# A new instruction order on four engines for the expert stage of a language-model tower

## The edit

The four loops over experts are written in another order; the functions that they call, and the work of each, are the same. The loops are cut at another place of the expert, so the indices are shifted. On VectorE, `write_list` comes right behind the `one_hot` operations and two `low_h` and ahead of `count_above` and `low_w1`, and `first_nbT` (the one evacuation of the first expert that VectorE does) directly ahead of the two `low_nbT`. On TensorE, `list_piece` comes later among the `up` products of the second block, and `ffn_T` of the next expert later among the `down` products. The order, old and new, in parts:

```diff
@@ gpsimd
-for x in range(-2, E):
-    each(scatter, x, 1, 0)
-    each(gather, x + 1, 1, 0)
-    each(scatter, x, 1, 1)
-    each(gather, x + 1, 1, 1)
-    each(gather, x + 1, 1, 2)
-    each(gather, x + 1, 1, 3)
-    each(scatter, x, 1, 2)
-    each(gather, x + 2, 0, 0)
-    each(scatter, x, 1, 3)
-    each(gather, x + 2, 0, 1)
-    each(gather, x + 2, 0, 2)
-    each(gather, x + 2, 0, 3)
-    each(scatter, x + 1, 0, 0)
-    each(scatter, x + 1, 0, 1)
-    each(scatter, x + 1, 0, 2)
-    each(scatter, x + 1, 0, 3)
+for x in range(-2, E):
+    each(gather, x + 1, 0, 2)
+    each(gather, x + 1, 0, 3)
+    each(scatter, x, 0, 3)
+    each(scatter, x, 1, 0)
+    each(gather, x + 1, 1, 0)
+    each(gather, x + 1, 1, 1)
+    each(scatter, x, 1, 1)
+    each(gather, x + 1, 1, 2)
+    each(gather, x + 1, 1, 3)
+    each(scatter, x, 1, 2)
+    each(scatter, x, 1, 3)
+    each(scatter, x + 1, 0, 0)
+    each(scatter, x + 1, 0, 1)
+    each(scatter, x + 1, 0, 2)
+    each(gather, x + 2, 0, 0)
+    each(gather, x + 2, 0, 1)
@@ scalar
...
-    each(evac_nbT, x + 1, 0, 0)
-    each(round_h, x, 1, 7)
-    each(round_nbT, x + 1, 0, 0)
-    each(evac_nbT, x + 1, 0, 1)
-    each(round_nbT, x + 1, 0, 1)
-    each(round_w1, x + 2, 0)
-    each(prepare_sum, x, 1, 1)
-    each(round_w2, x + 1, 2)
-    each(prepare_sum, x, 1, 2)
-    each(prepare_sum, x, 1, 3)
-    each(gelu, x + 1, 0, 0)
...
+    each(normalise, x + 1, 0, 3)
+    each(round_h, x, 1, 7)
+    each(evac_nbT, x + 1, 0, 0)
+    each(round_nbT, x + 1, 0, 0)
+    each(evac_nbT, x + 1, 0, 1)
+    each(round_nbT, x + 1, 0, 1)
+    each(round_w2, x + 1, 1)
+    each(gelu, x + 1, 0, 0)
...
+    each(prepare_sum, x + 1, 1, 0)
+    each(round_w1, x + 2, 0)
+    each(round_h, x + 1, 0, 7)
+    each(gelu, x + 1, 1, 0)
+    each(round_w1, x + 2, 1)
...
+    each(gelu, x + 1, 1, 3)
+    each(token_part, x + 2)
+    each(prepare_sum, x + 1, 1, 2)
+    each(round_h, x + 1, 1, 3)
+    each(round_b2, x + 2)
+    each(take_list, x + 2)
+    each(gelu, x + 1, 1, 4)
@@ vector
-for x in range(-3, E):
-    each(take_digit, x + 2, 0)
-    each(finish, x, 0, 3)
...
-    each(take_digit, x + 2, 2)
-    each(count_above, x + 2, 3)
-    each(low_h, x, 1, 6)
-    if x == -1:
-        first_nbT()
-    each(low_b2, x + 1)
-    each(take_digit, x + 2, 3)
-    each(count_above, x + 2, 4)
-    each(low_h, x, 1, 7)
-    each(low_nbT, x + 1, 0, 0)
-    each(take_digit, x + 2, 4)
-    each(low_nbT, x + 1, 0, 1)
-    each(count_above, x + 2, 5)
-    each(finish, x, 1, 0)
...
-    each(place_tokens, x + 2)
-    each(low_h, x + 1, 0, 7)
-    each(find_slots, x + 2)
-    each(begin_search, x + 3)
-    each(spread_slots, x + 2)
-    each(one_hot, x + 2, 0)
-    each(one_hot, x + 2, 1)
-    each(one_hot, x + 2, 2)
-    each(one_hot, x + 2, 3)
-    each(low_h, x + 1, 1, 0)
-    each(count_above, x + 3, 0)
-    each(finish, x + 1, 0, 0)
-    each(low_w1, x + 2, 0)
-    each(finish, x + 1, 0, 1)
-    each(write_list, x + 2)
-    each(low_h, x + 1, 1, 1)
-    each(finish, x + 1, 0, 2)
+for x in range(-2, E):
+    each(low_h, x, 0, 0)
...
+    each(mark, x + 1)
+    each(low_h, x, 0, 7)
+    each(place_tokens, x + 1)
+    each(low_h, x, 1, 0)
+    each(low_h, x, 1, 1)
+    each(finish, x, 0, 0)
+    each(finish, x, 0, 1)
+    each(finish, x, 0, 2)
+    each(find_slots, x + 1)
+    each(finish, x, 0, 3)
+    each(spread_slots, x + 1)
+    each(one_hot, x + 1, 0)
+    each(one_hot, x + 1, 1)
+    each(one_hot, x + 1, 2)
+    each(one_hot, x + 1, 3)
+    each(low_h, x, 1, 2)
+    each(low_h, x, 1, 3)
+    each(begin_search, x + 2)
+    each(write_list, x + 1)
+    each(count_above, x + 2, 0)
+    each(low_h, x, 1, 4)
+    each(take_digit, x + 2, 0)
+    each(low_h, x, 1, 5)
+    each(count_above, x + 2, 1)
+    each(low_w1, x + 1, 0)
+    each(take_digit, x + 2, 1)
+    each(count_above, x + 2, 2)
+    each(low_h, x, 1, 6)
+    each(take_digit, x + 2, 2)
+    each(low_h, x, 1, 7)
+    each(count_above, x + 2, 3)
+    each(low_w1, x + 1, 1)
+    if x + 1 == 0:
+        first_nbT()
+    each(low_nbT, x + 1, 0, 0)
+    each(low_nbT, x + 1, 0, 1)
+    each(low_w2, x + 1, 0)
+    each(finish, x, 1, 0)
+    each(finish, x, 1, 1)
+    each(take_digit, x + 2, 3)
+    each(finish, x, 1, 2)
+    each(finish, x, 1, 3)
+    each(count_above, x + 2, 4)
+    each(low_b2, x + 1)
@@ tensor
-for x in range(-2, E):
-    each(up, x, 0, 0)
-    each(count_round, x + 1, 5)
-    each(up, x, 0, 1)
-    each(up, x, 0, 2)
-    each(up, x, 0, 3)
...
-    each(rank_round, x + 1)
-    each(down, x, 0, 5)
-    each(up, x, 1, 0)
-    each(up, x, 1, 1)
-    each(down, x, 0, 6)
-    each(down, x, 0, 7)
-    each(up, x, 1, 2)
-    each(list_piece, x + 1, 0)
-    each(list_piece, x + 1, 1)
-    each(list_piece, x + 1, 2)
-    each(list_piece, x + 1, 3)
-    each(up, x, 1, 3)
-    each(count_round, x + 2, 0)
-    each(up, x, 1, 4)
-    each(up, x, 1, 5)
-    each(down, x, 1, 0)
-    each(count_round, x + 2, 1)
-    each(down, x, 1, 1)
-    each(up, x, 1, 6)
-    each(down, x, 1, 2)
-    each(count_round, x + 2, 2)
-    each(up, x, 1, 7)
-    each(down, x, 1, 3)
-    each(ffn_T, x + 1, 0, 0)
-    each(count_round, x + 2, 3)
-    each(down, x, 1, 4)
-    each(ffn_T, x + 1, 0, 1)
-    each(down, x, 1, 5)
-    each(count_round, x + 2, 4)
-    each(down, x, 1, 6)
-    each(down, x, 1, 7)
+for x in range(-2, E):
+    each(up, x, 0, 6)
+    each(ffn_T, x, 1, 0)
+    each(up, x, 0, 7)
+    each(count_round, x + 1, 7)
...
+    each(rank_round, x + 1)
+    each(down, x, 0, 5)
+    each(down, x, 0, 6)
+    each(down, x, 0, 7)
+    each(up, x, 1, 2)
+    each(up, x, 1, 3)
+    each(up, x, 1, 4)
+    each(down, x, 1, 0)
+    each(list_piece, x + 1, 0)
+    each(up, x, 1, 5)
+    each(list_piece, x + 1, 1)
+    each(list_piece, x + 1, 2)
+    each(list_piece, x + 1, 3)
+    each(down, x, 1, 1)
+    each(up, x, 1, 6)
+    each(count_round, x + 2, 0)
+    each(up, x, 1, 7)
+    each(down, x, 1, 2)
+    each(count_round, x + 2, 1)
+    each(down, x, 1, 3)
+    each(down, x, 1, 4)
+    each(count_round, x + 2, 2)
+    each(ffn_T, x + 1, 0, 0)
+    each(down, x, 1, 5)
+    each(ffn_T, x + 1, 0, 1)
+    each(down, x, 1, 6)
+    each(down, x, 1, 7)
+    each(count_round, x + 2, 3)
+    each(up, x + 1, 0, 0)
+    each(up, x + 1, 0, 1)
+    each(up, x + 1, 0, 2)
+    each(count_round, x + 2, 4)
+    each(up, x + 1, 0, 3)
+    each(down, x + 1, 0, 0)
+    each(up, x + 1, 0, 4)
+    each(count_round, x + 2, 5)
+    each(down, x + 1, 0, 1)
+    each(up, x + 1, 0, 5)
+    each(count_round, x + 2, 6)
```

More of the change, by code:

```diff
@@ L745, in _ @@
             for x in range(-2, E):
[L746 to L763, removed]
+                each(gelu, x, 1, 5)
                 each(round_h, x, 1, 4)
-                each(gelu, x, 1, 5)
+                each(prepare_sum, x, 1, 3)
+                each(round_h, x, 1, 5)
+                each(gelu, x, 1, 6)
                 each(normalise, x + 1, 0, 0)
[L767 to L773, removed]
                 each(round_h, x, 1, 6)
                 each(gelu, x, 1, 7)
-                each(round_w2, x + 1, 1)
+                each(normalise, x + 1, 0, 1)
+                each(normalise, x + 1, 0, 2)
+                each(round_w2, x + 1, 0)
+                each(normalise, x + 1, 0, 3)
+                each(round_h, x, 1, 7)
                 each(evac_nbT, x + 1, 0, 0)
-                each(round_h, x, 1, 7)
                 each(round_nbT, x + 1, 0, 0)
@@ L789, in _ @@
                 each(gelu, x + 1, 0, 1)
+                each(round_w2, x + 1, 2)
                 each(round_h, x + 1, 0, 1)
-                each(round_w2, x + 1, 3)
                 each(gelu, x + 1, 0, 2)
-                each(prepare_sum, x + 1, 0, 0)
                 each(round_h, x + 1, 0, 2)
-                each(prepare_sum, x + 1, 0, 1)
                 each(gelu, x + 1, 0, 3)
                 each(normalise, x + 1, 1, 0)
+                each(round_w2, x + 1, 3)
+                each(prepare_sum, x + 1, 0, 0)
+                each(prepare_sum, x + 1, 0, 1)
+                each(normalise, x + 1, 1, 1)
                 each(round_h, x + 1, 0, 3)
-                each(prepare_sum, x + 1, 0, 2)
-                each(normalise, x + 1, 1, 1)
                 each(gelu, x + 1, 0, 4)
-                each(round_h, x + 1, 0, 4)
                 each(normalise, x + 1, 1, 2)
@@ L805, in _ @@
                 each(gelu, x + 1, 0, 5)
+                each(round_h, x + 1, 0, 4)
+                each(evac_nbT, x + 1, 1, 0)
+                each(prepare_sum, x + 1, 0, 2)
+                each(round_nbT, x + 1, 1, 0)
+                each(evac_nbT, x + 1, 1, 1)
+                each(round_h, x + 1, 0, 5)
+                each(round_nbT, x + 1, 1, 1)
+                each(gelu, x + 1, 0, 6)
                 each(prepare_sum, x + 1, 0, 3)
-                each(round_h, x + 1, 0, 5)
-                each(gelu, x + 1, 0, 6)
-                each(evac_nbT, x + 1, 1, 0)
+                each(gelu, x + 1, 0, 7)
```

(90 more changed lines are left out.)

## The program it belongs to

```python
h = tok_embedding(x)                                # 8192 tokens, width 256
h = h + attention(layernorm(h), ...)
feat = layernorm(h)                                 # input of the experts
norm = layer_norm(feat, ln_g, ln_b)
scores = norm @ centroids.T                         # [8192, 8 experts]
for e in range(E):                                  # C = 1024 tokens to each expert
    s = jnp.where(taken, -jnp.inf, scores[:, e])
    _, idx = jax.lax.top_k(s, C)
    taken = taken.at[idx].set(True)
routed = feat[sort_by_expert].reshape(E, C, D)
h = layer_norm(routed, ln_g, ln_b)
h = jax.nn.gelu(jnp.einsum('ecd,edf->ecf', h, w1) + b1[:, None, :])   # F = 1024
h = jnp.einsum('ecf,efd->ecd', h, w2) + b2[:, None, :]
out = routed + h                                    # back in the order of the tokens, and added
```

## The kernel as it stood

| | |
|---|---|
| time, median of 3 runs | 874.92 us (873.51 to 875.39) |
| the profiled execution | 873.46 us, span 871.7 us, mean granted clock 0.96 |
| PE busy | 772.9 us, 89% of the span |
| DVE busy | 701.3 us, 80% |
| ACT busy | 602.6 us, 69% |
| POOL busy | 340.4 us, 39% |

### Its profile

How to read it: one execution, slowest core, us unless ns; L and a number is a source line. 1 busy time by engine, 2 the same in 40 slices (tenths; PEclk the granted TensorE clock), 3 DMA queues, 4 the chain that set the end, 5 groups by cost and what they waited for, 6 DMA issues and landing times.

```text
span 871.7 us, 14933 instructions
## 1 busy us (share of the span) xinstructions
PE 772.9 (89%) x4830; PEld 659.7 (76%) x4830; DVE 701.3 (80%) x1542; ACT 602.6 (69%) x1240; POOL 340.4 (39%) x457
## 2 busy tenths in 40 slices
PE   6999999999999999521498989999989999899996
PEld 5878888888888887411397878878878788798996
DVE  4589999999999999968778888798888978548441
ACT  2589889889989998510574856757657577586772
POOL 5234566665555547430303304333043241432521
PEclk9999999999999999865699999999999999999999
DMA  7311122222222211010403204123041040410210
GB/s 193 115 40 34 41 73 59 62 61 60 64 64 58 58 41 50 24 50 1 151 2 124 72 1 159 43 79 113 10 159 43 20 158 25 159 43 26 67 34 28
DMA packets 33806, 58.10 MB, mean 67 GB/s; under 512 B 5614, under 2 KB 25538, under 8 KB 33730
## 3 DMA queue, kind: packets, MB, share of 16 engines
q0 software_dynamic: 9216, 28.06, 11.6%
q1 hardware_dynamic: 23554, 28.47, 9.9%
q10 hardware_dynamic: 960, 0.63, 0.3%
HBM read 40.23 MB, written 16.91 MB: 66 GB/s over the span
## 4 chain that ended last, share of the span: by engine, by line
PE 27%; DVE 15%; issue 6%; DMA 5%; ACT 3%; POOL 2%; POOLq 0%; DVEq 0%; ACTq 0%
PE bank L1600 12%; PE bank L1617 12%; DMA hrow<-h_rows,lists 5%; DVE onehot L1217 4%; PE bank L1433 1%; DVE cnt L1133 1%; ACT nbT L717 1%; DVE hlo L1265 1%; DVE above L1126 1%; POOL hrow L493 1%; DVE w1lo L1235 1%; DVE xhat L1273 1%; DVE lohot L1202 1%; DVE tokhot L1207 1%; PE bank L1615 1%
## 5 line engine op out<-in xcount | busy, mean ns | idle before, releaser
L493 POOL DMA_INDIRECT hrow<-h_rows,lists x64 | 66.4, 1037 | 245.3 <-DVE lists L1228 225.8
L1617 PE MATMUL bank<-w2hi,hhi 128*128 128x256 f32 x512 | 148.5, 290 | 0.0
L1617 PE MATMUL bank<-w2hi,hlo 128*128 128x256 f32 x512 | 144.6, 282 | 0.0
L1617 PE MATMUL bank<-w2lo,hhi 128*128 128x256 f32 x512 | 144.4, 282 | 0.0
L736 ACT ACTIVATE hf<-bank,b1s 128x512 f32<-128x512 f32 x128 | 87.1, 680 | 82.5 <-DVE hlo L1265 42.1
L1265 DVE TENSOR_TENSOR hlo<-hf,hhi 128x512 fp32r<-128x512 f32 x128 | 87.6, 687 | 53.0 <-ACT hhi L743 52.3
L500 POOL DMA_INDIRECT out_rows<-xhat,lists x64 | 66.8, 1044 | 110.0 <-DVE xhat L1273 93.3
L1427 PE MATMUL bank<-proj,eT 128*128 128x265 f32 (+1 forms) x384 | 99.8, 396 | 1.4 <-DVE r L969 1.4
L1617 PEld LDWEIGHTS bank<-w2hi,hhi 128*128 128x128 f32 x512 | 97.7, 191 | 1.8
L1617 PEld LDWEIGHTS bank<-w2lo,hhi 128*128 128x128 f32 x512 | 97.7, 191 | 1.2
L1617 PEld LDWEIGHTS bank<-w2hi,hlo 128*128 128x128 f32 x512 | 97.5, 190 | 0.0
(11 more groups left out here) (206 smaller groups left out, 1887.0 us busy)
## 6 DMA issues: line engine op xcount, KB each, us to landing
h_rows<-hrow SPq DMA_DIRECT2D x16, 520.0 KB, 3.2
w1s<-in_w SPq DMA_DIRECT2D x8, 1024.0 KB, 4.9
w2s<-in_w SPq DMA_DIRECT2D x8, 1024.0 KB, 8.8
erow<-in_table,row_of POOLq DMA_INDIRECT x64, 3.6
b2s<-in_b SPq DMA_DIRECT2D x8, 128.0 KB, 3.2
hrow<-h_rows,lists POOLq DMA_INDIRECT x64, 2.8
out_rows<-xhat,lists POOLq DMA_INDIRECT x64, 2.7
work<-in_proj ACTq DMA_DIRECT2D x1, 340.0 KB, 4.4
```

The source lines that it names most:

```text
L493: pl.indirect_dma_start(grow[:, kb, s, :], None, h1_rows, which).then_inc(g_rows[kb][s], 16)
L1617: x = mm(banks[2 + s][:, 0:D], h[:, f, a], w[:, f, :], start=False, stop=(f == FC - 1 and n == 2))
```

## On the chip

The edit saved 3.0% of the run time.

| | before | after |
|---|---|---|
| time of the executions | 874.92 us median (873.51 to 875.39) | 849.33 us median; 849.33 and 846.05 us undisturbed |
| the profiled execution | 873.46 us, span 871.7 us | 849.33 us, span 847.6 us |
| ratio | | 0.9698, 95% interval 0.9671 to 0.9725 |

A forecast was written before the change was run, and what follows sets the result against it. The prediction took TensorE to bound the expert stage; 874.9 us less 17.5 us for seven experts and 4 us at the first expert gave 853 us, 8 times in 10 between 841 and 869 us.

The forecast's parts named there:

- 3.3 us of an expert idle: Expert stage: TensorE is busy for 53.36 of an expert's 56.70 us, so 3.3 us are idle.
- 1.7 us more lost to the clock: Where the one-hot matrices are made: a granted clock of 0.81 over 9 us costs about another 1.7 us.
- 5 us could be had by order: Each expert: about 5 us can be had by order alone, with no work added or removed.
- VectorE's one-hot pieces: One-hot stretch: TensorE waits for these pieces; with later list products most of that wait goes and the clock holds.
- the way from the list to the transposes: List to last transposes: undisturbed length as at the first expert, 8.86 us, with 1 to 2 us of waiting left.
- 2.5 us for each of seven experts, 17.5 us: Expert stage: net saving taken as half of the 5 us, 2.5 us for each of seven experts, 17.5 us.
- about 4 us at the first expert: First expert: list out 2.2 us earlier and low rows no longer behind search rounds, together about 4 us saved.
- a tail of the same length: End of the kernel: the tail keeps its length.
- Its way to a slower kernel: Before each `ffn_T`: gathers still take 13 us, TensorE waits 6 to 7 us, clock lower, about 895 us; slower 0.12.

## Afterwards

### Why the time came out as forecast, though some of its steps were wrong

The main cause: TensorE no longer runs dry while VectorE makes the one-hot matrices for the next expert's list. Before, in the experts with a search beside them, it waited there for 3.2 to 3.3 us where its clock stayed full (a GELU 1.6, a count 1.0, the one-hots 0.7), and for 1.8 to 1.9 us where the clock had fallen and the work took 1.4 us longer; after, it has no gap in that stage. That the gain needs this is shown by the kernel after with the four list products alone put two to three products earlier on TensorE: TensorE waits there for 3.1 us of an expert, for the one-hots themselves, its clock falls behind them, and the kernel takes 875.5 us, as much as before the change. The second cause: the way from the list to the next expert's transposes fits behind the products that are left, because the list goes out ahead of the counting and of the low part of w1, and the weight loads start behind the gathers. The kernel after with the list put back behind that work took 858.0 us; the kernel before with the loads alone held back took 864.8 us in place of 873.3 on the same chip. The first gives nothing without the second: with the waits for the GELU and the count alone taken away, the kernel before took 885.4 us, since TensorE then waited at the transposes instead (2.8 us in place of 1.2, the lower clock behind it), and the list came 0.6 us later by that edit. The two do not account for the whole: with these waits taken away and the loads held back, the kernel before took 863.5 us, 9.8 of the 25.6 us. In that kernel the list came 10.0 us behind the start of the one-hots, in the new order 6.5. What the other parts of the new order bring was not tried one by one; among them is GpSimd's order, which no longer puts a scatter (1.05 us) between the four gathers.

Point by point:

- The prediction took TensorE as the bound, with 3.3 us of an expert idle and 1.7 us more lost to the clock, so that 5 us could be had by order. Half right. Of the 3.3 us only 1.8 stood in the stage of the one-hots, 1.5 at the transposes. And another expert of the same trace, at full clock, took 56.50 us against 56.70 with the clock at 0.97: before the change the fallen clock cost almost nothing, for TensorE stood waiting for the gathered rows a little later anyway, and the list came 9.41 us behind the start of the one-hots in both. What the full clock saved went into longer waits (4.5 us of idle time in place of 3.3). The 1.7 us were not a term of their own. What bounded an expert was a ring: one-hots, list, gathers, transposes, products, and the one-hots again.
- It took TensorE to wait there for VectorE's one-hot pieces, and with later list products the wait to go and the clock to hold. The outcome came (no wait, clock 1.00 in most experts), the reading of the wait was the failed step: the pieces made 0.7 of the 3.3 us in an expert at full clock; 1.6 us were a GELU behind the low rows of `low_h(1,1)`, which VectorE did only after the counting and the low part of w1, and 1.0 us a search count. The new order puts the one-hots behind two `low_h` and brings two more right after them.
- It expected the way from the list to the transposes to become as short as at the first expert, 8.9 us, with 1 to 2 us of waiting left. Right: 9.23 us and 1.0 us. That the weight loads were in the way was confirmed by holding them back alone: 13.4 us fell to 9.8.
- It took 2.5 us for each of seven experts, 17.5 us. This term was mis-sized twice, in opposite directions: five experts saved 4.0 to 4.6 us each, 21.6 us, and two lost 0.4 us each, 20.8 us in all. Those two have little or no search beside them, and took only 53.7 and 51.0 us before the change. In them TensorE now waits at the transposes alone: in the first for 1.9 us in place of 2.4 us of waits before, but with the clock at 0.97 behind it and 0.9 us more of busy time, in the second for 1.6 us in place of 1.1. The half that was taken of the 5 us was a guess: 5 us less the 1 to 2 us of waiting that it expected would be 3 to 4.
- It took about 4 us at the first expert, and a tail of the same length. The first `up` product started 4.6 us earlier (427.65 to 423.05); the list went out 3.2 us earlier, where 2.2 were forecast. (2.4 of these 4.6 us fall into the first of the five experts' savings above.) The tail, taken to keep its length, from the last expert's transposes to the end, was 1.1 us shorter.
- Its way to a slower kernel was gathers that still take 13 us, 6 to 7 us of waiting before the transposes in place of 3.3, a lower clock behind them, and about 895 us. The 3.3 us were all of an expert's idle time; at the transposes it was 1.5. Not met by the change, but its like was seen: in the kernel before with only the waits for the GELU and the count removed, TensorE waited 2.8 us there and ran the next products at the lower clock, 885.4 us.

The sum gave 853 us; 849.33 and 846.05 us were measured. That it came so near is in part luck: a half that no row gave stood against experts that saved more and two that saved nothing.

### What to carry to other kernels

Where engines hand work round in a ring, a wait that is taken away at one place comes back at the next unless the rest of the ring also gets shorter: cut the way back first, then the wait. An order of several engines is one object; moving four small products by two or three places undid all of the gain here, so look for what TensorE has in hand while another engine does its longest block. Before pricing a fallen clock, look for the same stretch at full clock in the same trace, and count the experts in which the effect can act at all.

### What the runs showed of the hardware

TensorE's granted clock went down behind some of its gaps, and not behind others of the same length. In the kernel with the list products earlier, TensorE was busy for 2.88 us of the 6 us of the one-hots, and the granted clock was 0.59 over the next 6 us, mostly the lower of its two levels (1.2 and 2.4 GHz); products of 0.28 us took 0.41. The Trainium skill, TensorE: Matmul & The Clock Gate, section "What's actually happening", says that "the default state is throttled, and activity releases the throttle"; by that rule a gap can cost more than its length, and the trace agrees: 2.1 us more of idle time than in the kernel after came with 2.5 us more of busy time (53.78 against 51.24). In the kernel after, a wait of 1.0 us at the transposes left the clock at 1.00, and one of 1.9 us, at the sixth expert, was followed by transposes of 1.12 us in place of 0.66 and a mean of 0.97. In the kernel before, a wait of 0.6 us for the one-hots was followed by a granted clock of 0.87 over the next 6 us in one expert (576 to 582), and of 1.00 in another (633 to 639).

Weight loads issued by SyncE slow the gathers by GpSimd beside them. In the kernel before with the loads alone held back, the time from the list to the last normalised rows fell from 13.4 to 9.8 us, while GpSimd began the last gather 6.6 us behind the list in both. The Trainium skill, DMA: Bandwidth & Descriptors, section "Issuing engines are not separate DMA queues", says that transfers issued by different engines run on the same 16 DMA engines and interleave; the trace agrees, by that fall of 3.5 us.
